# Four layers, two with experts, on one core: the first block's slots in two runs of tiles, with half of its row writes in the last feed-forward, and that stage written out without loops

## The edit

Block 0's slots now lie in two runs of tiles. The first run has FULL = 25 tiles, which the first eight sequences (16 of the 32 token tiles) fill by themselves; everything else of block 0 goes to the second run. Stage 4 waits for the first 32 row writes at tile 0 and for the other 32 at tile 25. GpSimd issues the first 32 in the ticks, the other 32 ahead of its first three scatters, and the 64 of block 1 ahead of the scatters 3 to 18, four to each. A block has 71 tiles instead of 72. The ring of gated rows has 48 places instead of 32 and lies in buffers of earlier stages. VectorE has more slot arithmetic for block 0 and takes one tick more for it. All engines run stage 4 without loops. The sums of block 0 start at other steps of a group of three tiles.

```diff
-    RING = 32
+    RING = 48
...
-    NGB = NTB * K + E
+    NGB = (NTB * K * P + E * (P - 1)) // P
+    SUB = NTB // 2
+    FULL = -(-(SUB * K * P - E * (P - 1)) // P)
...
-        YS = rows_sb[:, 0:RING, 0:D]
+        YS = [t[:, i * D:(i + 1) * D] for t in (wflat, gflat, b2flat) for i in range(RING // 3)]
...
+        full_upto = in_xp(E)
...
-        ROUTED = ROUTING + 5
+        ROUTED = ROUTING + 6
...
-        DISPATCH1 = 17
-        UNROLLED = 28
...
-            sp.wait_ge(d_sc[0], 16 * K * NTB)
-
...
+            def load_slots(n):
+                u = n % 4
                 reused(sp, e_gate, n, 4, per=2)
                 reused(sp, e_xt, n, 4)
-                sp.dma_start(XS[:, u], slots_dram[bass.ds(n * P, P)]).then_inc(e_in[u], 16)
-            pipeline(sp, NGB, 0, load_slots, peel=4)
-            sp.wait_ge(d_sc[1], 16 * K * NTB)
-            for_more(sp, NGB, GIVEN, load_slots)
-
-            for u in range(4):
-                sp.wait_ge(e_sc[u], 16 * (NGB // 4))
+                sp.dma_start(XS[:, u], slots_dram[n * P:(n + 1) * P]).then_inc(e_in[u], 16)
...
-            for n in range(GIVEN, NG):
-                load_slots(n, n % UNROLL)
-                if (n - GIVEN) % PER_SUM == 0:
+            for n in range(NG):
+                if n == 0:
+                    sp.wait_ge(d_sc[0], 16 * K * SUB)
+                if n == FULL:
+                    sp.wait_ge(d_sc[1], 16 * K * (NTB - SUB))
+                if n == NGB:
+                    sp.wait_ge(d_sc[2], 16 * K * NTB)
+                load_slots(n)
+                if n >= GIVEN and (n - GIVEN) % PER_SUM == PER_SUM - 1:
                     j = (n - GIVEN) // PER_SUM
                     if j > 0:
                         store_sum(j - 1)
+                    else:
+                        for u in range(4):
+                            sp.wait_ge(e_sc[u], 16 * len(range(u, NGB, 4)))
                     load_first_y(j)
...
-                                          rows_sb[:, j], None).then_inc(d_sc[j // NTB], 16)
+                                          rows_sb[:, j], None).then_inc(d_sc[2 if j >= NTB else j // SUB], 16)
...
-                    for j in range((t - ROUTED) * NTB // (DISPATCHED - ROUTED), min((t - ROUTED + 1) * NTB // (DISPATCHED - ROUTED), NTB)):
-                        dispatch(j)
+                    for i in range((t - ROUTED) * SUB * K // (DISPATCHED - ROUTED), min((t - ROUTED + 1) * SUB * K // (DISPATCHED - ROUTED), SUB * K)):
+                        dispatch(i // K, (i % K,))
...
-            for n in range(NG + N_SC):
-                if n >= DISPATCH1:
-                    for i in range((n - DISPATCH1) * 11 // 4, min((n - DISPATCH1 + 1) * 11 // 4, NTB * K)):
-                        dispatch(NTB + i // K, (i % K,))
-                if n >= N_SC:
-                    give(n - N_SC)
+                                      YS[m % RING], None, bounds_check=K * NT * P - 1, oob_is_err=False).then_inc(e_sc[v], 16)
+
+            def give_and_dispatch(first, end, dispatched, end_dispatched):
+                of_one = (end_dispatched - dispatched) // (end - first)
+                for m in range(first, end):
+                    for i in range(dispatched + (m - first) * of_one, dispatched + (m - first + 1) * of_one if m < end - 1 else end_dispatched):
+                        dispatch(i // K, (i % K,))
+                    give(m)
+            give_and_dispatch(0, 3, SUB * K, NTB * K)
+            give_and_dispatch(3, 19, NTB * K, NT * K)
+            for m in range(19, NG):
+                give(m)
...
-                    if not isinstance(m, int) or m >= RING:
-                        act.wait_ge(e_sc[v], (m - v) * 4 + 16 - RING * 4)
-                    act.activation(YS[:, m % RING] if isinstance(m, int) else YS[:, bass.ds(m % RING, 1)].rearrange("p o c -> p (o c)"), ps[6 + v % 2][:, 0:D], ACT.Copy, scale=gate[:, bass.ds(m, 1)]).then_inc(e_ys, 1)
+                    if m >= RING:
+                        act.wait_ge(e_sc[v], (m - RING) // 4 * 16 + 16)
+                    act.activation(YS[m % RING], ps[6 + v % 2][:, 0:D], ACT.Copy, scale=gate[:, bass.ds(m, 1)]).then_inc(e_ys, 1)
...
-            for n in range(RING + 8):
-                ffn1(n, n % UNROLL)
-            for_more(act, RING + 8, NG, ffn1)
-            for n in range(NG, NG + N_SC):
+            for n in range(NG + N_SC):
                 ffn1(n, n % UNROLL)
...
+            def whole_tiles(count, rounded, out):
+                if rounded:
+                    qlink_(dve.tensor_scalar(cnt[0], count, float(P - 1), None, ALU.add))
+                    count = cnt[0]
+                qlink_(dve.tensor_copy(cnt_i, count))
+                qlink_(dve.tensor_scalar(cnt_i, cnt_i, P.bit_length() - 1, None, ALU.logical_shift_right))
+                qlink_(dve.tensor_copy(out, cnt_i))
+
+            def before(tiles, upto, out):
+                qlink_(dve.tensor_tensor_scan(upto, ones[:, 0:E], tiles, 0.0, ALU.mult, ALU.add))
+                qlink_(dve.tensor_tensor(out, upto, tiles, ALU.subtract))
...
             def counts_tiles(b):
                 R = R_of[b]
                 dve.wait_ge(q_read, (b + 1) * E)
                 qlink_(dve.tensor_tensor(R[5], R[6], R[5], ALU.subtract))
...
+                whole_tiles(at_tile(b, NTB - 1), True, cnt[1])
...
+            def counts_full():
+                whole_tiles(at_tile(0, SUB - 1), False, cnt[4])
+                before(cnt[4], cnt[2], cnt[3])
+                qlink_(dve.tensor_scalar(cnt[0], cnt[3], -1.0, float(FULL), ALU.mult, ALU.add))
+                qlink_(dve.scalar_tensor_tensor(cnt[4], cnt[0], 0.0, cnt[4], ALU.max, ALU.min))
+                before(cnt[4], full_upto, cnt[3])
...
+            def counts_rest():
+                qlink_(dve.tensor_tensor(cnt[1], cnt[1], cnt[4], ALU.subtract))
+                before(cnt[1], cnt[2], cnt[0])
+                qlink_(dve.tensor_tensor(cnt[0], cnt[0], cnt[4], ALU.subtract))
+                qlink_(dve.tensor_scalar(cnt[0], cnt[0], float(FULL), float(P), ALU.add, ALU.mult))
+                qlink_(dve.tensor_scalar(cnt[3], cnt[3], float(P), None, ALU.mult))
+                qlink_(dve.tensor_tensor(cnt[3], cnt[3], cnt[0], ALU.subtract))
+                qlink_(dve.tensor_scalar(cnt[4], cnt[4], float(P), None, ALU.mult))
...
+            def slots_split():
+                R = R_of[0]
+                qlink_(dve.tensor_tensor(R[5], R[0], R[5], ALU.add))
+                qlink_(dve.tensor_tensor(R[1], R[5], ot(cnt[4]), ALU.is_lt))
+                qlink_(dve.tensor_tensor(R[1], R[1], ot(cnt[3]), ALU.mult))
+                qlink_(dve.tensor_tensor(R[5], R[5], ot(cnt[0]), ALU.add))
+                qlink_(dve.tensor_tensor(R[5], R[5], R[1], ALU.add))
...
+            def table_split():
+                qlink_(dve.tensor_tensor(etmp_of[0][:, 0:FULL], oe(gidx[:, 0:FULL], FULL), ot(full_upto, FULL), ALU.is_ge))
+                qlink_(dve.tensor_tensor(etmp_of[0][:, FULL:], oe(gidx[:, 0:NGB - FULL], NGB - FULL), ot(cnt[2], NGB - FULL), ALU.is_ge))
...
                 if t == ROUTING + 3:
-                    of_counts(0)
+                    ranks_taken(0)
+                    counts_scan(0)
+                    counts_tiles(0)
                 if t == ROUTING + 4:
-                    of_slots(0)
+                    counts_full()
+                    counts_rest()
                 if t == ROUTING + 5:
-                    of_table(0)
+                    slots_split()
+                    slots_of(0, 0)
+                    slots_of(0, 1)
+                if t == ROUTING + 6:
+                    table_split()
+                    table_expert(0)
+                    table_steps(0)
             dve.wait_ge(f_xb, B)
...
-            for n in range(UNROLLED):
-                ffn1(n, n % UNROLL)
-                second_route(n)
-            for_more(dve, UNROLLED, GIVEN, ffn1)
...
-            for n in range(GIVEN, NG):
+            for n in range(NG + N_SC):
                 ffn1(n, n % UNROLL)
-                if (n - GIVEN) % PER_SUM == PER_SUM - 1:
+                second_route(n)
+                if GIVEN <= n < NG and (n - GIVEN) % PER_SUM == PER_SUM - 2:
                     first_sum((n - GIVEN) // PER_SUM)
-            for n in range(NG, NG + N_SC):
-                ffn1(n, n % UNROLL)
...
-            for n in range(UNROLLED):
+            for n in range(NG + N_SC):
+                if n == NGB:
+                    pe.wait_ge(q_etab, BLOCKS)
...
-            for_more(pe, UNROLLED, NGB, ffn1)
-            pe.wait_ge(q_etab, BLOCKS)
-            for_more(pe, NGB, NG, ffn1)
-            for n in range(NG, NG + N_SC):
-                ffn1(n, n % UNROLL)
```

More of the change, by code:

```diff
@@ L311, in build @@
         pad_out = sem("pad_out"); d_pad = [sem(f"d_pad{i}") for i in range(BLOCKS)]
-        d_sc = [sem(f"d_sc{i}") for i in range(BLOCKS)]
+        d_sc = [sem(f"d_sc{i}") for i in range(3)]
         e_in = [sem(f"e_in{i}") for i in range(4)]
@@ L442, in load_pad @@
```

(38 more changed lines are left out.)

## The program it belongs to

```python
def reference(x, adj, ...):                       # x (32, 256, 128), adj (32, 256, 256), float32
    x = x + gnn_ref(layernorm(x), adj, ...)       # stage 1: adjacency times normalized tokens
    x = x + ffn_by_sequence(layernorm(x), ...)    # stage 2: two of 8 experts for each sequence
    x = x + gated_gnn(layernorm(x), adj, ...)     # stage 3: adjacency again, gates, elu
    x = x + ffn_by_token(layernorm(x), ...)       # stage 4, below
    return x

def ffn_by_token(x, router_w, w1, w2, w3):
    flat = x.reshape(-1, C)                       # 8192 tokens of 128 values
    probs = softmax(flat @ router_w.T)            # 8 experts
    topk_probs, topk_idx = top_k(probs, 2)        # two experts for each token
    topk_probs = topk_probs / (sum(topk_probs) + 1e-9)
    gates = einsum('nk,nke->ne', topk_probs, one_hot(topk_idx, 8))
    h = silu(einsum('nc,ehc->neh', flat, w1)) * einsum('nc,ehc->neh', flat, w3)   # H = 341
    y = einsum('neh,ech->nec', h, w2)
    return einsum('ne,nec->nc', gates, y).reshape(B, T, C)
```

## The kernel as it stood

| what | value |
|---|---|
| time, median of 3 runs (lowest to highest) | 837.85 us (837.82 to 843.23) |
| profiled execution, its own time | 844.57 us |
| its span in the trace | 841.9 us |
| TensorE (PE) busy | 706.6 us, 84% |
| GpSimd (POOL) busy | 548.2 us, 65% |
| VectorE (DVE) busy | 519.1 us, 62% |
| ScalarE (ACT) busy | 479.9 us, 57% |
| chain that ended last, by engine | PE 52%, POOL 18%, DVE 13%, issue 7% |
| granted TensorE clock, mean | 0.925 of full speed |

### Profiler output for the unedited kernel

The page is one execution under the profiler, slowest core; times in us unless marked ns, Lnnn a source line. Parts: engine busy times, 40 slices in busy tenths (PEclk is TensorE's granted clock), DMA queues, the critical chain, the costliest instruction groups (busy, mean ns, idle before and its releaser), DMA issues.

```text
span 841.9 us, 20021 instructions
## 1 busy us (share of the span) xinstructions
PE 706.6 (84%) x4302; PEld 576.3 (68%) x4303; DVE 519.1 (62%) x2647; ACT 479.9 (57%) x1268; POOL 548.2 (65%) x791
## 2 busy tenths in 40 slices
PE   4999988979589888825877699999999999999960
PEld 4888876968467787712555488887777777777750
DVE  4877743445889769853777487444444445555525
ACT  2566674856487886536675355555555555555530
POOL 6999963545798554788888246777777774444430
PEclk9999995988799999968897599999999999999995
DMA  6986623597025279601331122222222233333328
GB/s 198 290 268 199 181 88 95 161 286 194 0 77 173 66 196 236 159 32 57 102 96 40 36 54 75 81 82 82 80 80 76 63 92 93 112 110 111 111 66 283
DMA packets 116043, 102.79 MB, mean 122 GB/s; under 512 B 13278, under 2 KB 98531, under 8 KB 115976
## 3 DMA queue, kind: packets, MB, share of 16 engines
q1 hardware_dynamic: 105064, 82.89, 35.5%
q0 software_dynamic: 8736, 17.08, 6.0%
q10 hardware_dynamic: 2176, 2.10, 0.7%
HBM read 62.64 MB, written 40.42 MB: 122 GB/s over the span
## 4 chain that ended last, share of the span: by engine, by line
PE 52%; POOL 18%; DVE 13%; issue 7%; DMA 4%; SPq 3%; ACT 2%; POOLq 0%; DVEq 0%; ACTq 0%
PE PS L1553 12%; PE PS L1577 10%; PE PS L1578 10%; PE PS L1569 6%; POOL slots_dram L592 5%; PE PS L1460 3%; POOL q L539 3%; POOL xx L552 3%; PE PS L1472 2%; POOL rstd L557 2%; PE PS L1562 2%; POOL rstd L615 2%; DMA W2b<-in_L_ffn_W 2%; DVE AJ L1192 1%; SPq L432 1%
## 5 line engine op out<-in xcount | busy, mean ns | idle before, releaser
L637 POOL DMA_INDIRECT y_dram<-rows_sb,scatter_i x144 | 143.8, 998 | 119.8 <-ACT rows_sb L828 94.4
L1291 DVE TENSOR_TENSOR xb<-PS,W2b 128x341 f32<-128x341 f32 x144 | 74.2, 515 | 130.7 <-ACT W2b L820 127.8
L592 POOL DMA_INDIRECT slots_dram<-rows_sb,slot_i x128 | 127.2, 994 | 37.8 <-issue 31.3
L1553 PEld LDWEIGHTS PS<-w2T,yb 128*128 128x128 f32 (+1 forms) x864 | 112.2, 190 | 44.1 <-issue 38.5
L1553 PE MATMUL PS<-w2T,yb 128*128 (+1 forms) x864 | 125.0, 281 | 1.4 <-ACT yb L834 1.4
L820 ACT ACTIVATE W2b<-PS 128x341 f32<-128x341 f32 x144 | 65.8, 457 | 83.5 <-PE PS L1578 83.0
L1577 PE MATMUL PS<-w1T,W2b 128*128 x288 | 107.8, 456 | 0.0
L1578 PE MATMUL PS<-w3T,W2b 128*128 x288 | 106.9, 453 | 0.0
L828 ACT ACTIVATE rows_sb<-PS,gate 128x128 f32 (+1 forms) x144 | 53.0, 368 | 73.5 <-PE PS L1553 71.3
L1460 PE MATMUL PS<-rows_sb,W1b 128*128 128x256 f32 x256 | 69.8, 422 | 10.3 <-DMA W2b<-in_L_ffn_W 10.3
L1578 PEld LDWEIGHTS PS<-w3T,W2b 128*128 128x128 f32 x288 | 55.3, 192 | 28.3 <-issue 0.9
(11 more groups left out here) (262 smaller groups left out, 1638.5 us busy)
## 6 DMA issues: line engine op xcount, KB each, us to landing
slots_dram<-pad_row SPq DMA_DIRECT2D x8, 1188.0 KB, 7.8
W2b<-slots_dram SPq DMA_DIRECT2D x144, 66.0 KB
AJ<-in_adj SPq DMA_DIRECT2D x32, 256.0 KB, 3.2
adjT_dram<-AT SPq DMA_DIRECT2D x32, 256.0 KB, 3.1
W1b<-in_L_ffn_W SPq DMA_DIRECT2D x64, 128.0 KB, 2.5
W2b<-in_L_ffn_W SPq DMA_DIRECT2D x64, 128.0 KB, 2.7
AT<-adjT_dram SPq DMA_DIRECT2D x32, 256.0 KB, 2.7
X<-in_x SPq DMA_DIRECT2D x32, 128.0 KB, 3.7
```

Of the source, the lines that this page charges most:

```text
L592: gp.indirect_dma_start(slots_dram, bass.IndirectOffsetOnAxis(ap=slot_i[:, j, k:k + 1].bitcast(mybir.dt.uint32), axis=0), rows_sb[:, j], N ...
L637: gp.indirect_dma_start(y_dram, bass.IndirectOffsetOnAxis(ap=scatter_i[:, m:m + 1].bitcast(mybir.dt.uint32), axis=0), YS[:, m % RING], Non ...
L1291: dve.tensor_tensor(hh[:, v % 2, 0:H], ps[3 + v % 2][:, 0:H], sg[:, v % 2], ALU.mult).then_inc(e_hh, 1)
L1553: last = pe.matmul(ps[6 + v % 2][:, 0:D], hhT[0:h, v % 2, c], w2T[0:h, bass.ds(e_of_y, 1), c].rearrange("p o d -> p (o d)"), start=(c == 0 ...
```

## Timing with the edit

Run time went down by 4.0%.

The changed kernel takes 806.2 us (median of 4 runs, 805.98 to 807.85), the kernel before 839.49 us (4 runs, 837.82 to 843.23): a ratio of 0.960 with a 95% interval of 0.956 to 0.964, faster by 4%. The forecast was 796 us.

A forecast was written before the change was run, and what follows sets the result against it. GpSimd's row writes were taken to bound most ticks, and TensorE, never pausing, stage 4. From 837.85 us, less 29 (ticks), 9 (no loops) and 4.5 (fewer tiles), came about 795 us; predicted 796 us, between 785 and 811.

The forecast's parts named there:

- That GpSimd set the ticks: From block-0 routing (about 342 us) to the last feed-forward (about 475 us), GpSimd sets most ticks, issuing 64 row writes.
- That each write taken out gives back 1.2 us, except in eight middle ticks: Ticks before the last feed-forward: 32 writes leave, 38 us at most; 29 us less after middle-tick discount and slot arithmetic.
- the discount for the middle ticks: Middle ticks, about 408 to 443 us: VectorE and TensorE nearly full, so half a microsecond for each of eight ticks.
- the full credit: Ticks outside the eight middle ones: each row write taken out counted at 1.2 us.
- The slot arithmetic at 3 us: VectorE in the ticks: some eighteen more small operations cost about 3 us.
- The straight code at 9 us: Stage 4 on TensorE: without loops about 112 tiles gain 0.083 us each (2.338 to 2.255 us), 9 us.
- That the postponed work would not stop TensorE: Stage 4: GpSimd's 286 us stay under TensorE's 320 us; late writes end about 43 us in, tile 25 due at 56.
- The other side that the forecast named: Stage 4: postponed writes late for tile 25 and block 1, TensorE waits, about 848 us; chance of slower 0.02.
- 29 + 9 + 4.5 = 42 us: Forecast gains: ticks 29 us, stage 4 without loops 9 us, two tiles fewer (71 a block, not 72) 4.5 us.

## Looking back

### Why the prediction was right in kind and 10 us too low

**The main cause of the gain is that 32 indirect row writes left the ticks before the last feed-forward.** With all 64 writes put back into the ticks, and everything else as changed, the kernel took 830.39 us instead of 806.2 us: 24.2 of the 32.3 us that lie between 838.52 us (before) and 806.2 us. Writing out the loops is the second part: done alone in the kernel before, it brought 7.9 us. Two tiles fewer bring about 4.5 us, and the rest of the change, the longer slot arithmetic with its extra tick above all, takes about 4.3 us back; these two were not run apart.

**That GpSimd set the ticks: right for most of them.** Before, a late tick of 3.58 us was filled by a power of 0.74 us, a small product and two row writes at 1.2 us each, without a wait. GpSimd spent that time on issuing, not on moving data: between 440 and 470 us its 16 row writes took 16.37 of 30 us, and with its other work it was busy for 24.57 us, while the DMA engines were busy at a share of 0.14. The Trainium skill, page "Perfetto Trace Analysis", section "What 'DMA-bound' means", counts as a kind of its own the window in which the track of the issuing engine is solid with DMA slices that stand for making descriptors and not for moving data. The trace agrees in part: the DMA engines have room, by the share of 0.14, but the track is not solid, as the writes fill 16.37 of 30 us and the powers and products the rest.

**That each write taken out gives back 1.2 us, except in eight middle ticks: this step failed.** It gave 38 us at most and about 33 us after the discount for the middle ticks; 24.1 us were measured in the ticks. The forecast looked at what GpSimd would need without the write and not at what the other engines would. How long the ticks took in the changed code with all 64 writes of block 0 in them, with 32, and with none (the number of writes in brackets):

| ticks | 64 writes | 32 writes | none |
|---|---|---|---|
| the first, in which GpSimd also works for the feed-forward of stage 2 | 70.1 us (14) | 62.8 us (7) | 55.7 us |
| the seven light ones behind them | 28.1 us (16) | 20.4 us (8) | 20.3 us |
| the eight middle ones | 35.3 us (19) | 31.4 us (9) | 30.9 us |
| the late ones | 26.6 us (15) | 21.5 us (8) | 19.9 us |
| all | 160.1 us | 136.0 us | 126.9 us |

Among the first ticks the full credit was right: there one with two writes fell from 5.05 us before to 3.80 us with one. In the middle ticks the discount was right: 35.3 us before and 31.4 us after, 0.49 us a tick where half a microsecond was forecast. Its reason was overstated, as VectorE and TensorE were busy for about 26 of 35 us there, not nearly full; and more than eight of the writes that left had stood in these ticks, so the rest was credited with too many. The light ticks gave 7.7 us for eight writes, a little under the full credit, and the late ones 5.1 us for seven. A late tick that was 3.58 us with two writes was 2.98 us with one, and still 2.98 us with none; five late ticks in a row took 19.1, 16.9 and 16.75 us. Just below GpSimd's 3.58 us stood another chain, ScalarE's exponential and VectorE's work behind it, at 2.98 us, and it set the tick as soon as one write had left. So the first 32 writes taken out gave 24.1 us and the next 32 only 9.1 us, nearly all of it in the first kind of tick.

**The slot arithmetic at 3 us: somewhat too low.** It is 4.3 us by subtraction, with a longer end of the kernel in it, and the ticks alone became 3.8 to 6.0 us longer for the same 64 writes.

**The straight code at 9 us: right in mechanism, a little too high.** TensorE's tiles went from 2.338 to 2.255 us as forecast, and 7.9 us came out, of which the interval is 5 to 10.6 us. The pace of 2.338 us was read from 16 late tiles; TensorE's first twelve looped tiles still took 2.26 us each. The Trainium skill, page "Advanced Engine Details and Errata", section "Control Flow Timing", gives about 108 ns for a compare-and-branch. A round of four tiles lost 9.35 - 9.02 = 0.33 us, so the trace shows a round of the loops to cost more here than one such branch.

**That the postponed work would not stop TensorE: right.** The last of the 32 late writes was issued at 489.85 us, 39 us after TensorE's first tile of the stage (451.0 us), against 43 us in the forecast, and eight tiles take 18.05 us around 512 us, where tile 25 is run, and 18.04 us around 690 us, beside the first sums. From the last power of the ticks to the last matmuls of the stage it is 332.1 us with the 32 writes in it and 332.25 us without them, so they cost nothing there: TensorE needs 2.255 us for each tile and GpSimd about 1.26 us for each issue. The other side that the forecast named, waits up to 848 us, did not come; its 38 us on top of 795 us would be 833 us, and the rest of the 848 us was given no working.

In sum the forecast was 29 + 9 + 4.5 = 42 us; it came to 24.2 - 4.3 + 7.9 + 4.5 = 32.3 us, where the 4.3 us are what makes the sum close. Nearly all of what is missing is the credit for ticks that other engines already held.

### What to carry to other kernels

When work is taken off the engine that fills a periodic step, credit it only down to the next chain in that step: lay the period without the work beside the chain through the other engines, in each kind of step. Here the first half of the writes in the ticks was worth 24 us and the second only 9 us. And the work is best put where another engine is full for long and the issuing engine has room: 32 postponed issues were free beside TensorE's tiles, while the other 32, moved in one piece between the ticks and that stage, made the kernel 30 us slower.

### What the hardware showed unasked

TensorE's granted clock in short stretches that the change doesn't touch goes with a large part of the 4 us by which the two profiles differ before the change acts. In the first routing, between 133 and 137 us, the kernel before had 0.50 of full speed and the changed one 0.75, and between 137 and 141 us 0.50 and 0.83 (from 129 to 133 us it was the other way round, 0.93 and 0.68, with TensorE busy for 2.02 and 3.25 of 4 us). The same six transposes took these times, in the kernel before and then in the changed one, by TensorE's timeline:

```profile
133.60 1.40 PE L1403 MATMUL PS<-ident,gT 128*128 128x128 f32 x6
```

```profile
133.08 0.81 PE L1431 MATMUL PS<-ident,gT 128*128 128x128 f32 x6
```

1.40 us is the lower of the two levels (1.2 GHz), 0.81 us the higher one (2.4 GHz) in part or in full. At VectorE's first step behind this routing (153.36 and 151.34 us) the kernels are 2.0 us apart. Most of the rest comes at a second place, where TensorE waits for weights of the feed-forward of stage 2. Their transfer took 5.01 us in the kernel before and 4.05 us in the changed one, and the same eight matmuls behind it took 3.78 us (from 184.77 us) and 2.89 us (from 181.82 us). From 184 to 188 us the granted clock was 0.50 before and 0.73 in the changed kernel; at VectorE's next step (191.44 and 187.37 us) the two are 4.1 us apart. Executions of the kernel before spread from 835.42 to 841.85 us; whether these stretches account for that was not tried.
